# GroupNorm, Laplacian stencil and 1x1 convolution: the next image's statistics on ScalarE moved two pairs later

### What is the reference?

```python
B, C, H, W = 16, 192, 128, 128
lap = [[0, -1, 0], [-1, 4, -1], [0, -1, 0]]          # depthwise, padding 1

def gn(v, G=32, eps=1e-5):                             # over 6 channels x 128 x 128
    g = v.reshape(B, G, C // G, H, W)
    m, s = g.mean((2, 3, 4), keepdims=True), g.var((2, 3, 4), keepdims=True)
    return ((g - m) / sqrt(s + eps)).reshape(v.shape)

h = gn(x)
h = h + depthwise_conv(h, lap)
out = x + conv1x1(h, merge_w) + merge_b                # 192 -> 192 channels
```

### What was edited?

Step k of the next image's statistics was taken in pair j = k - 4 (the first four in the last four pairs of the image before); it is now taken in pair j = k - 2. The last step, k = 15, so moves from pair 11 to pair 13. The square root on ScalarE and the group averages on TensorE move from behind pair 12 to behind pair 13. VectorE's list of work and the places of TensorE's channel sums stay as they were.

```diff
 STEPS = 2 * SUBS
-EARLY = 4
+EARLY = 2
 
 SUMS_AT = (0, 2, 4, 5, 7, 8, 10, 11)
...
                 after, k = divmod(j + EARLY, STEPS)
                 if img + 1 + after < B:
                     statistics(img + 1 + after, k)
-                if j == 12 and img + 1 < B:
+                if j == 13 and img + 1 < B:
                     deviation(img + 1)
...
                 if img + 1 < B:
                     if j in SUMS_AT:
                         sum_channels(img + 1, SUMS_AT.index(j))
-                    if j == 12:
+                    if j == 13:
                         group_averages(img + 1)
```

### What did one profiled run look like?

One profiled execution on the slowest core, in us unless ns is written; L12 is line 12 of the kernel. 1 busy time (PEld: TensorE's weight loads), 2 busy tenths in 40 slices (PEclk: granted clock), 3 DMA queues, 4 the chain that ended last, 5 costly groups with the idle time before them and its releaser, 6 DMA issues.

```text
span 1683.2 us, 13695 instructions
## 1 busy us (share of the span) xinstructions
PE 1519.8 (90%) x4972; PEld 450.3 (27%) x4972; DVE 1425.5 (85%) x877; ACT 1314.3 (78%) x1538; POOL 0.2 (0%) x4
## 2 busy tenths in 40 slices
PE   4499898999989899898998989999898998989998
PEld 1223232222222223222222322223222232222322
DVE  2798898998888888898897989888888888988995
ACT  5686887978879597886978779798795978879655
POOL 0000000000000000000000000000000000000000
PEclk8699999999999999999999999999999999999999
DMA  9275766747566575665747667585665757667233
GB/s 401 115 274 199 290 252 239 298 195 306 230 271 262 219 296 232 276 248 234 298 192 293 238 244 293 210 319 216 271 258 233 285 219 280 245 246 304 124 147 152
DMA packets 37075, 416.86 MB, mean 248 GB/s; under 512 B 4112, under 2 KB 4112, under 8 KB 4240
## 3 DMA queue, kind: packets, MB, share of 16 engines
q1 hardware_dynamic: 37008, 415.99, 62.6%
HBM read 211.50 MB, written 204.47 MB: 247 GB/s over the span
## 4 chain that ended last, share of the span: by engine, by line
PE 49%; DMA 31%; ACT 13%; DVE 5%; issue 2%; SPq 0%; DVEq 0%; ACTq 0%
DMA ring<-x_dram 17%; DMA out_dram<-ring 13%; PE ps L444 9%; PE ps L446 9%; PE ps L449 9%; PE ps L450 8%; PE ps L445 8%; ACT unused L190 5%; PE xsum L397 5%; ACT ring L216 3%; ACT ring L219 2%; DVE q L332 2%; DVE z L340 1%; ACT ps L207 1%; DVE z L352 1%
## 5 line engine op out<-in xcount | busy, mean ns | idle before, releaser
L340 DVE TENSOR_TENSOR z<-q 128x3118 f32<-128x3118 f32 x128 | 435.9, 3405 | 129.6 <-PE ps L451 128.8
L352 DVE SCALAR_TENSOR_TENSOR z<-ring,z 128x3118 f32<-128x3118 f32 x128 | 435.3, 3400 | 0.6
L190 ACT ACTIVATE unused<-ring 128x2048 uint8<-128x2048 f32 x128 | 247.0, 1930 | 214.0 <-DMA ring<-x_dram 214.0
L444 PE MATMUL ps<-z,wts 128*128 128x512 f32 x512 | 304.4, 677 | 119.1 <-ACT ps L207 102.5
L207 ACT COPY ps<-ring 128x1536 f32<-128x1536 f32 x256 | 373.6, 1460 | 34.7 <-PE ps L458 12.4
L332 DVE TENSOR_TENSOR q<-ring 128x3119 f32<-128x3119 f32 x107 | 364.7, 3408 | 13.5 <-DVE q L345 0.7
L216 ACT ACTIVATE ring<-ps,bias 128x1024 f32<-128x1024 f32 x256 | 283.0, 1105 | 36.3 <-PE ps L447 36.3
L447 PE MATMUL ps<-z,wts 64*128 64x512 f32 x512 | 295.4, 656 | 0.0
L446 PE MATMUL ps<-z,wts 64*128 64x512 f32 x512 | 295.4, 656 | 0.0
L449 PE MATMUL ps<-z,wts 128*128 128x512 f32 x512 | 290.6, 648 | 0.0
L445 PE MATMUL ps<-z,wts 128*128 128x512 f32 x512 | 277.8, 625 | 0.0
(11 more groups left out here) (60 smaller groups left out, 569.3 us busy)
## 6 DMA issues: line engine op xcount, KB each, us to landing
out_dram<-ring SPq DMA_DIRECT2D x128, 1560.0 KB, 5.2
ring<-x_dram SPq DMA_DIRECT2D x96, 1560.0 KB, 6.5
ring<-x_dram SPq DMA_DIRECT2D x32, 1755.0 KB, 7.1
const<-consts_dram SPq DMA_DIRECT2D x1, 625.0 KB, 11.5
```

What stands on the lines that cost most here:

```text
L190: op = act.activation(unused[:, 0:2 * n].rearrange("p (t r c) -> p t r c", t=2, c=W), rows[:, 0:2], ACT.Square, accum_out=mine[:, 0])
L340: dve.tensor_tensor(z[:, g % 2, 1:n - 1], q[:, 1:n - 1], q[:, ROW + 2:ROW + n], ALU.add).then_inc(s_ready, 1)
L352: dve.scalar_tensor_tensor(out=zs, in0=flat(img, SUB * s, SUB)[:, 1:n - 1], scalar=5.0, in1=zs, op0=ALU.mult, op1=ALU.subtract).then_inc(z ...
L444: pe.matmul(top, w_aa, zt[:, 0], start=False, stop=False, skip_group_check=True)
```

### What were the times without the change?

| | before |
|---|---|
| time, median of 3 runs | 1684.71 us (1681.69 to 1686.46) |
| profiled execution: time / span | 1684.97 / 1683.2 us |
| TensorE matmul busy | 1519.8 us (90%) |
| VectorE busy | 1425.5 us (85%) |
| ScalarE busy | 1314.3 us (78%) |
| chain that ended last, by engine | PE 49%, DMA 31%, ACT 13%, DVE 5%, issue 2% |
| mean granted TensorE clock | 0.965 |

### What happened to the run time?

Run time went up by 3.9%.

| | before | after |
|---|---|---|
| time, median | 1683.20 us (4 runs, 1680.12 to 1686.46) | 1750.08 us (4 runs, 1747.83 to 1750.59) |
| ratio, 95% interval | | 1.0394 [1.0371, 1.0418] |
| span of the profiled execution | 1683.2 us | 1748.8 us |
| mean granted TensorE clock | 0.965 | 0.928 |

The kernel is 3.9% slower, 67 us, inside the range. From the page of the kernel after: the span, the engines, and the chain that ended last.

What follows compares the result with a forecast made beforehand. Three almost evenly shared engines, bound by whichever is held: an image takes 4.4 + 33.3 + 68 = 105.7 us against 101.3, fifteen times 4.4 is 66 us; with slow pairs and a shorter end about +69 us, 1754 us (1736 to 1772).

Steps and rivals of the forecast that it cites:

- 4.4 us from the end of pair 13 to the adding up: End of each image: VectorE's adding up of the statistics was to follow 4.4 us behind TensorE's pair 13, not pair 11.
- 33.3 us of VectorE's work: From the adding up to the end of the next image's sub-tile 1 stencil, before which TensorE can't start pair 2: 33.3 us.
- 68 us of mixing from pair 2 to pair 13: TensorE, each image: twelve pairs at 5.05 us and seven channel sums at 1.0 us, 68 us.
- ScalarE's waits for loads would vanish: ScalarE's first pass over a chunk: 214.0 us in 42 waits, expected to vanish with places some 10 us later.
- The hold of TensorE behind pair 13: End of each image: TensorE without data for about 8.5 us, behind the late adding up and sub-tile 7's stencil.
- pairs at a lower clock: TensorE after a stall: a pair at a lower clock could add up to 1 us an image.
- the end was to be 1 us shorter: End of the kernel: one wait less was to take 1 us off.
- The way to the other side: Only TensorE's 8.5 us holds count, VectorE's lateness is absorbed: about 1665 us; chance of over 0.3% faster 0.05.

### Why was the prediction right, and where a term of it was off?

The main cause is shown. The last of the next image's statistics on ScalarE comes two pairs later (a pair is half a sub-tile of eight rows, 16 to an image), and VectorE, which works in order, adds them up ahead of the last stencil of the image; from there 33.2 us of VectorE's work lie in front of pair 2 of the next image. With this late adding up the kernel takes 1750.08 us. With the statistics at the same late places, but an adding up that leaves out the last chunk's and so doesn't wait for them, and with the averages and the square root behind pair 12 again, it took 1619.98 us in one run. So the lateness of the adding up, with the averages and the square root that have to follow it, costs some 130 us; how much each of these would cost alone at the late places is not shown. What the later places give, statistics that no longer wait for their loads, is some 65 us (1684.58 to 1619.98 us). The difference is the net loss, measured as 67 us.

- The prediction built an image's cycle of three pieces: 4.4 us from the end of pair 13 to the adding up, 33.3 us of VectorE's work, and 68 us of mixing from pair 2 to pair 13, 105.7 us in all. Measured were 4.5 us (889.43 to 893.89), 33.2 us, 68.0 us (927.15 to 995.17), and 105.8 us from one adding up to the next over the launch. The chain of waits runs through the second and the third piece. At the first it runs through ScalarE, which works without a pause from the end of pair 12 on and is ready for the rest of pair 13 only 0.1 us after TensorE has mixed it. The prediction reckoned with TensorE alone there; that ScalarE was no later is luck.
- That ScalarE's waits for loads would vanish was right: 214.0 us before, none after. The net time shows no gain from it, as the cycle above, now the longer one, holds no step that depends on a load; before, loads and the stores that free their places were 31% of the chain, and after 1%.
- The hold of TensorE behind pair 13 was put at 8.5 us and is 8.6 us. It is what catches the eye in the timeline, and fifteen of them are about as long as the 130 us, but it isn't the cost: with the stencil put ahead of the adding up and the averages one pair later the hold was gone, and the time fell by 25 us only, to 1724.75 us. The idle time moved to the next image's pair 0, 6.84 us. What counts is the length of VectorE's chain, 1.6 us an image shorter there.
- The other part of the change, the later averages and square root, does not carry the loss: alone, with the statistics left where they were, the kernel took 1686.25 us, ratio 1.0017 [0.9996, 1.0038]. It isn't free either: VectorE then waited for the averages and took some 40 us instead of 34.6 us from the adding up to the stencil that pair 2 needs, which used up just the room that the loads had left. In the change this wait does not arise, as the averages are done while VectorE makes the last stencil.
- The cost is in the second pair: with the statistics one pair later instead of two, and the averages and square root where the change puts them, the kernel took 1686.24 us, 64 us less than with two and no more than before (ratio 1.0015 [0.9986, 1.0044]). One pair was already enough to take the statistics' waits for loads from 214.0 to 1.8 us.
- The mean granted clock fell from 0.965 to 0.928, and TensorE was busy 1563.6 us instead of 1519.8 us with the same instructions. This is not the cause: of the 29 pairs that took over 5.4 us in the trace after, 15 are pairs 14, 13 are pairs 0 and one is a pair 2, and pairs 14 and 0 run beside VectorE's part of the chain.

Two terms were off. The sum held some 4 us for pairs at a lower clock; in the kernel after the pair on the chain (pair 2) ran at full clock in 14 of fifteen images (in the one at 927.15 us at a granted clock of 1.00 in 5.05 us) and 1.7 us longer in one. And the end was to be 1 us shorter; from the last adding up to the end it went from 1683.2 - 1567.7 = 115.5 us to 1748.8 - 1636.0 = 112.8 us, 2.7 us. Together they make the 4 us between 1754 and 1750 us.

The way to the other side that the prediction priced (some 147 us back, 102.5 from waits for seeds and 45 from slow restarts, against holds of 128 us) was mis-sized: with the late adding up taken out, 65 us came back and not 147. VectorE then became what pair 2 waits for, TensorE's waits for the stencil rose from 16.2 to 59.2 us, and pair 2 ran slow in every image. In the kernel after, the slow restarts did not go either, as TensorE's busy time shows. The three engines are so evenly used that a wait taken from one is soon limited by the next.

### What carries over to other kernels?

When work on one engine is put later to get it clear of its loads, look for the in-order consumer of its last piece, and count from there round to the same point of the next iteration: that loop, and not the idle time that shows beside it, sets the period. A hold on the busiest engine is a price only if it lies in that loop; test it by taking the hold away and seeing whether the idle time only moves. And a wait that goes from the list doesn't mean that time came back: with the averages and the square root alone put one pair later, TensorE's waits for seeds fell from 102.5 to 16.7 us, its waits for the stencil came to 103.6 us, and the total time was the same, because a second way round was as long as the first.

### What did the runs show of the hardware?

TensorE's granted clock often fell behind a wait, but the length of the wait alone did not tell when. With the statistics one pair later, pair 2 waited at least 3.28 us in all fifteen images and took 6.7 us or more each time from its first start to its last end, against 5.1 us at full clock. In the kernel after the same wait of 3.28 us came in three images: pair 2 then took 6.8 us in one, and 5.1 us in the other two. Behind a wait of 1.65 us it took 5.1 us, but pair 0 of the same image, behind five small products and a wait of 0.76 us, ran at 0.74 and took 6.8 us. Nor did the clock always fall before the engine went on. Three windows (the first two with the statistics one pair later, behind 3.28 us; the third from the kernel after, behind the same wait; us and instructions by engine, granted clock, DMA share, GB/s):

```profile
794.70:795.50 0.80, 0.80 (x2) 0.46 (x3) 0.80 (x1) 0.80 (x2) 0.00 (x0) 0.93 0.99 421
795.50:798.50 3.00, 3.00 (x5) 0.84 (x5) 2.83 (x3) 0.14 (x2) 0.00 (x0) 0.50 0.66 283
...
1352.06:1357.10 5.04, 5.04 (x14) 1.47 (x14) 4.87 (x3) 2.26 (x4) 0.00 (x0) 1.00 0.58 206
```

The first pair went on near full clock (1.00, 2.4 GHz), fell to half of it (0.50, 1.2 GHz) while TensorE was busy, and rose again. With the adding up not waiting for the last chunk, a pair 2 that ran at a mean of 0.62 behind a wait of 3.23 us began at 0.50, stayed there for 5.7 us and ended at 1.00. What a slow pair costs depends on where it stands: on the chain 1.4 to 2.8 us an image, beside it nothing that shows in the time.

The Trainium skill, "TensorE: Matmul & The Clock Gate", Part 1, says that an idle engine falls to 1.2 GHz, and that the number of matmuls at the low clock at a kernel's start differs between runs of one kernel. The trace agrees on the first where the wait was long: behind pair 13 of the kernel after, TensorE stood idle for 5.29 us, and the averages and the first 5 us of pair 14 ran at 0.50. No run here counts the second. The whole time of a kernel differs too: ten runs of the kernel with the statistics one pair later go from 1676.58 us at a mean granted clock of 0.957 to 1696.72 us at 0.946, 19 runs of the kernel before from 1675.84 to 1691.92 us, and the four runs of the kernel after lie within 3 us. What the spread of the ten comes from is not shown, since only one of them has a trace.
